# Product-key memory with a scan on one core: dense heads 3 and 7 in place of 6 and 7, sums over states in two halves of a PSUM bank, causal mask in bf16

**Profiler page.** One profiled execution on the slowest core, in us unless ns is written; L12 is line 12 of the kernel. 1 busy time (PEld: TensorE's weight loads), 2 busy tenths in 40 slices (PEclk: granted clock), 3 DMA queues, 4 the chain that ended last, 5 costly groups with the idle time before them and its releaser, 6 DMA issues.

```text
span 5406.1 us, 66079 instructions
## 1 busy us (share of the span) xinstructions
PE 3769.9 (70%) x16088; PEld 2291.1 (42%) x16088; DVE 3567.8 (66%) x12821; ACT 2953.1 (55%) x7782; POOL 3838.0 (71%) x3654
## 2 busy tenths in 40 slices
PE   5345555668778867777788867777788846667766
PEld 2123333334445434445445534435445534444545
DVE  5687768877887687767777688767777745512211
ACT  4357545665565565575574565575575534434443
POOL 0377777777757677777777577777777777777773
PEclk6566666669879869868878868868879967878766
DMA  5244334342333343342343343342342222222220
GB/s 124 69 119 124 96 93 111 102 117 77 99 90 76 93 120 89 90 119 71 87 116 78 86 119 93 84 119 78 82 113 69 66 57 64 65 57 68 57 52 24
DMA packets 219537, 474.61 MB, mean 88 GB/s; under 512 B 76996, under 2 KB 89988, under 8 KB 218116
## 3 DMA queue, kind: packets, MB, share of 16 engines
q0 software_dynamic: 116736, 239.31, 17.4%
q1 hardware_dynamic: 102422, 231.08, 15.9%
HBM read 450.06 MB, written 20.05 MB: 87 GB/s over the span
## 4 chain that ended last, share of the span: by engine, by line
DVE 27%; PE 22%; POOL 21%; issue 14%; ACT 13%; DMA 2%; DVEq 1%; SPq 0%; POOLq 0%; ACTq 0%
POOL rows L684 21%; ACT rows L835 7%; PE small L1574 4%; DVE arena L1057 4%; PE wide L1542 3%; PE acc L1472 3%; PE s_bank L1484 2%; PE small L1558 2%; DVE arena L1046 2%; DVE arena L1040 2%; DVE hot_f L1224 2%; PE wide L1551 2%; DVE e_ring L1067 2%; PE wide L1410 1%; DVE rows L1306 1%
## 5 line engine op out<-in xcount | busy, mean ns | idle before, releaser
L684 POOL DMA_INDIRECT rows<-in_tables,row_i x3648 | 3837.5, 1052 | 1492.7 <-issue 1489.0
L835 ACT ACTIVATE rows<-rows,weight 128x128 f32<-128x128 f32 x3648 | 1088.9, 390 | 326.4 <-DMA rows<-in_tables,row_i 325.8
L1484 PE MATMUL s_bank<-turned_parts,select 128*128 128x384 bf16 x1920 | 480.8, 365 | 341.2 <-ACT e_ring L779 339.2
L1457 PE MATMUL ysum<-arena,fold 128*64 128x384 f32 x768 | 462.9, 696 | 272.6 <-DVE arena L1040 269.1
L1574 PEld LDWEIGHTS small<-rows,ident 128*128 128x128 f32 x3648 | 615.6, 261 | 58.0 <-issue 56.0
L1574 PE MATMUL small<-rows,ident 128*128 128x128 f32 x3648 | 628.6, 345 | 14.9 <-DVE rows L1306 14.7
L1472 PE MATMUL acc<-e_ring,t_ring 128*128 128x384 f32 x1280 | 601.6, 555 | 12.5 <-issue 12.5
L1306 DVE TENSOR_TENSOR rows<-rows 128x1024 f32<-128x1024 f32 x228 | 278.3, 1220 | 491.5 <-ACT rows L835 491.3
L1542 PE MATMUL wide<-k_t,q_t 64*128 64x512 f32 (+3 forms) x960 | 456.0, 594 | 94.4 <-issue 78.3
L1551 PE MATMUL wide<-ident,prob 128*128 128x128 f32 x1440 | 287.5, 346 | 312.6 <-ACT prob L821 312.0
L1067 DVE SCALAR_TENSOR_TENSOR e_ring<-m_bank,e_ring 128x384 f32<-128x384 f32 x640 | 352.0, 550 | 226.5 <-ACT e_ring L779 101.5
(11 more groups left out here) (175 smaller groups left out, 5672.4 us busy)
## 6 DMA issues: line engine op xcount, KB each, us to landing
b_ring<-bc_rows SPq DMA_DIRECT2D x192, 384.0 KB
c_ring<-bc_rows SPq DMA_DIRECT2D x192, 384.0 KB
rows<-in_tables,row_i POOLq DMA_INDIRECT x3648
t_ring<-in_dense_tables SPq DMA_DIRECT2D x160, 256.0 KB
bc_rows<-bc_f SPq DMA_DIRECT2D x48, 384.0 KB
arena<-in_x SPq DMA_DIRECT2D x11, 1024.0 KB, 9.9
arena<-in_x SPq DMA_DIRECT2D x3, 896.0 KB, 12.9
out<-out_s SPq DMA_DIRECT2D x36, 32.0 KB
```

The lines of the kernel that those rows point to most:

```text
L684: nc.gpsimd.indirect_dma_start(rows[:, i % SLOTS, j, :], None, tables, bass.IndirectOffsetOnAxis(ap=row_i[:, g % AHEAD, at:at + 1], axis=0 ...
L835: last = nc.scalar.mul(rows[:, at, j, :], rows[:, at, j, :], weight[:, g % AHEAD, h, j:j + 1])
L1457: nc.tensor.matmul(ysum[DIM:P, 0:CH], fold[:], cy_r[u % 2], start=(p == 0), stop=(p == PAIRS - 1)).then_inc(y_summed, 1)
L1484: mm = nc.tensor.matmul(s_bank[:, 0:CH], select[:, c, :], turned_parts[:, n % 2, d, i, :], start=(i == 0), stop=(i == 2))
```

**Starting point.**

| what | value |
|---|---|
| median of 3 runs | 5416.41 us |
| the profiled execution's own time | 5407.95 us |
| its span | 5406.1 us |
| busy: TensorE matmul, VectorE, ScalarE, GpSimd | 70%, 66%, 55%, 71% |
| mean granted TensorE clock | 0.765 |
| the chain that ended last | VectorE 27%, TensorE 22%, GpSimd 21%, issue 14%, ScalarE 13%, DMA 2% |
| indirect DMAs issued by GpSimd | 3648 (228 heads of 16) |

**Task.**

```python
# recurrence: h[t] = lam[t] * h[t-1] + b[t] u[t] sqrt(1 - lam[t]^2 + 1e-6), for each channel and state
_, h = jax.lax.associative_scan(combine, (lam, bu), axis=1)
y = jnp.einsum('bln,blnd->bld', c, h)                 # sum over the 64 states
return jax.nn.gelu(skip, approximate=False) * y @ W_out.T
...
kv_scores, indices = _pk(x, Wq_pk, pk_keys)           # the best 16 of 64 x 64 keys, for token and head; softmax
k = jnp.einsum('bnhk,bnhkd->bnhd', kv_scores, keys_table[ind])
v = jnp.einsum('bnhk,bnhkd->bnhd', kv_scores, values_table[ind])
sim = jnp.einsum('bihd,bjhd->bhij', q, k)
sim = jnp.where(causal, sim, neg)
attn = jax.nn.softmax(sim, axis=-1)
out = jnp.einsum('bhij,bjhd->bhid', attn, v)
```

**Change tried.** It does five things. The dense heads become 3 and 7, so that each of the second and the fourth step of a tile has one gathered head; the groups of three in which row numbers are worked out become 0 to 2 and 4 to 6 there. TensorE takes scan units in pairs: the even one goes into partitions 0 to 63 of `ysum`, the odd one into 64 to 127, and VectorE joins the halves once for each chunk, by a copy and an add. The products that TensorE sums have three slots in place of two. The causal mask is turned to bf16 once, and is added by a bf16 matmul. The padded input of the convolution holds one chunk in place of three, and VectorE carries its last three columns over.

```diff
+CY_SLOTS = 3
-DENSE_HEADS = (6, 7)
+DENSE_HEADS = (3, 7)
 def row_groups(g):
+    if dense_tile(g):
+        cuts = (-1, *DENSE_HEADS, HEADS)
+        return [heads for heads in (tuple(range(a + 1, b)) for a, b in zip(cuts, cuts[1:])) if heads]
...
-        causal = sb("causal", [P, P])
+        causal = sb("causal", [P, P], BF16)
-        upad = sb("upad", [P, LEN + TAPS - 1])
+        upad = sb("upad", [P, CH + TAPS - 1])
...
                 elif part == 1:
-                    scale("in", n, x_c[:, cols])
+                    if n:
+                        dve.wait_ge(convolved, TAPS * n)
+                        if n % CHUNKS:
+                            nc.vector.tensor_copy(upad[:, 0:TAPS - 1], upad[:, CH:]).then_inc(history, 1)
+                        else:
+                            nc.vector.memset(upad[:, 0:TAPS - 1], 0.0).then_inc(history, 1)
+                        dve.wait_ge(history, n)
+                    scale("in", n, x_c)
...
-                    ring_free(dve, y_summed, u - 1)
-                    nc.vector.tensor_tensor(cy_r[u % 2], hs_r[u % 2], c_ring[:, u // 2 % 2, u % 2, :], ALU.mult
+                    ring_free(dve, y_summed, u - CY_SLOTS + 1)
+                    nc.vector.tensor_tensor(cy_r[u % CY_SLOTS], hs_r[u % 2], c_ring[:, u // 2 % 2, u % 2, :], ALU.mult
...
             def gate_rows(n):
                 dve.wait_ge(y_summed, (n + 1) * PAIRS)
-                nc.vector.tensor_tensor(gy, gate[:, cols_of(n)], ysum[DIM:P, 0:CH], ALU.mult).then_inc(gated, 1)
+                nc.vector.tensor_copy(gy, ysum[0:DIM, 0:CH]).then_inc(joined, 1)
+                dve.wait_ge(joined, 2 * n + 1)
+                nc.vector.tensor_tensor(gy, gy, ysum[DIM:P, 0:CH], ALU.add).then_inc(joined, 1)
+                dve.wait_ge(joined, 2 * n + 2)
+                nc.vector.tensor_tensor(gy, gate[:, cols_of(n)], gy, ALU.mult).then_inc(gated, 1)
...
                 u = unit_at(j, LAG)
-                if u is not None:
-                    n, p = divmod(u, PAIRS)
+                if u is not None and u % 2:
+                    n, p = divmod(u - 1, PAIRS)
                     pe.wait_ge(cy_ready, u + 1)
                     if p == 0:
                         ring_free(pe, gated, n)
-                    nc.tensor.matmul(ysum[DIM:P, 0:CH], fold[:], cy_r[u % 2], start=(p == 0),
-                                     stop=(p == PAIRS - 1)).then_inc(y_summed, 1)
+                    for side in range(2):
+                        nc.tensor.matmul(ysum[DIM * side:DIM * side + DIM, 0:CH], fold[:],
+                                         cy_r[(u - 1 + side) % CY_SLOTS], start=(p == 0), stop=(p == PAIRS - 2)
+                                         ).then_inc(y_summed, 1)
...
-                nc.tensor.matmul(wide_flat[:, n - P:n], ident[:], causal[:], start=False, stop=True
+                nc.tensor.matmul(wide_flat[:, n - P:n], ident_b[:], causal[:], start=False, stop=True
                                  ).then_inc(wide_use.filled, 1)
```

More of the change, by code:

```diff
@@ L381, in program @@
         carry = sb("carry", [P, PAIRS])
-        arena = sb("arena", [P, 12 * CH])
+        arena = sb("arena", [P, 13 * CH])
         x2 = arena[:, 0:64 * VARS].rearrange("p (t v) -> p t v", v=VARS)
@@ L387, in ring @@
             return [arena[:, (first + i) * CH:(first + i + 1) * CH] for i in range(n)]
-        lam_r, v_r, z_r, hs_r, cy_r = ring(0, 3), ring(3, 3), ring(6, 2), ring(8, 2), ring(10, 2)
+        lam_r, v_r, z_r, hs_r, cy_r = ring(0, 3), ring(3, 3), ring(6, 2), ring(8, 2), ring(10, CY_SLOTS)
         b_ring = sb("b_ring", [P, 2, 2, CH])
@@ L458, in program @@
         raw_a, *sp = [prob[:, i * PAIRS:(i + 1) * PAIRS] for i in range(5)]
+        causal_f = prob[:, 512:512 + P]
         fourier_in = sem("fourier_in")
@@ L475, in program @@
         convolved = sem("convolved")
+        history = sem("history")
         u_copied = sem("u_copied")
@@ L491, in program @@
         y_summed = sem("y_summed")
+        joined = sem("joined")
         gated = sem("gated")
@@ L517, in program @@
         loads = [
-            (ident[:], ident_d), (fold[:], fold_d), (causal[:], causal_d), (wqpk_s, w_qpk), (keys_s, keys),
+            (ident[:], ident_d), (fold[:], fold_d), (causal_f, causal_d), (wqpk_s, w_qpk), (keys_s, keys),
             (win[:, 0, :], w_in[:, 0:DIM]), (win[:, 1, :], w_in[:, DIM:]), (win[:, 2, :], w_in[:, DIM:]),
@@ L729, in front @@
                     full(("in", n, "proj"))
-                    nc.scalar.copy(upad[:, TAPS - 1:][:, cols_of(n)], wide[:, 1, 0:CH]).then_inc(u_copied, 1)
+                    nc.scalar.copy(upad[:, TAPS - 1:], wide[:, 1, 0:CH]).then_inc(u_copied, 1)
                     ring_free(act, gated, n - CHUNKS + 1)
@@ L963, in _ @@
             setting(nc.vector.tensor_copy(ident_b[:], ident[:]))
+            setting(nc.vector.tensor_copy(causal[:], causal_f))
             grid = [KEYS, KEYS, KEYS]
@@ L998, in front @@
             def front(n, part):
-                cols, u = cols_of(n), u_t[:, n % 2, :]
+                u = u_t[:, n % 2, :]
                 if part == 0:
@@ L1002, in front @@
                 elif part == 1:
-                    scale("in", n, x_c[:, cols])
+                    if n:
[6 more added lines that the diff above has]
+                    scale("in", n, x_c)
                 elif part == 2:
                     dve.wait_ge(u_copied, n + 1)
-                    lo = n % CHUNKS * CH
-                    nc.vector.tensor_scalar(u, upad[:, lo:lo + CH], cw[:, 0:1], cb[:, 0:1],
+                    nc.vector.tensor_scalar(u, upad[:, 0:CH], cw[:, 0:1], cb[:, 0:1],
                                             ALU.mult, ALU.add).then_inc(convolved, 1)
@@ L1011, in front @@
                         dve.wait_ge(convolved, TAPS * n + k)
-                        nc.vector.scalar_tensor_tensor(u, upad[:, lo + k:lo + k + CH], cw[:, k:k + 1],
+                        nc.vector.scalar_tensor_tensor(u, upad[:, k:k + CH], cw[:, k:k + 1],
                                                        u, ALU.mult, ALU.add).then_inc(convolved, 1)
@@ L1105, in _ @@
             groups = range(2 * HEADS)
-            last_two = slice(DENSE_HEADS[0], DENSE_HEADS[-1] + 1)
+            dense_two = slice(DENSE_HEADS[0], DENSE_HEADS[-1] + 1, DENSE_HEADS[-1] - DENSE_HEADS[0])
             def half_of(k):
@@ L1124, in find_a @@
                         apart[:].rearrange("p d s k -> p s d k"),
-                        sims[:].rearrange("p (s h) k -> p s h k", s=2)[:, :, last_two, :],
-                        top_v[:].rearrange("p (s h) j -> p s h j", s=2)[:, :, last_two, 0:1].broadcast_to(by_side),
+                        sims[:].rearrange("p (s h) k -> p s h k", s=2)[:, :, dense_two, :],
+                        top_v[:].rearrange("p (s h) j -> p s h j", s=2)[:, :, dense_two, 0:1].broadcast_to(by_side),
                         ALU.subtract))
@@ L1234, in counts @@
                 d = len(DENSE_HEADS)
-                after(nc.vector.tensor_scalar(flags[:], cand[:, last_two, :], LOWEST, None, ALU.is_equal))
+                after(nc.vector.tensor_scalar(flags[:], cand[:, dense_two, :], LOWEST, None, ALU.is_equal))
                 for a in range(5):
@@ L1429, in front @@
             def front(n, part):
-                cols = cols_of(n)
                 if part == 0:
@@ L1440, in front @@
                     free_wide(("in", n, "proj"))
-                    project(0, slice(DIM, P), win[:, 0, :], x_c[:, cols])
-                    project(1, slice(0, P), win[:, 1:3, :], x_c[:, cols]).then_inc(wide_use.filled, 1)
+                    project(0, slice(DIM, P), win[:, 0, :], x_c)
+                    project(1, slice(0, P), win[:, 1:3, :], x_c).then_inc(wide_use.filled, 1)
                 else:
@@ L1564, in row_sum @@
                 if dense_head(g, h):
-                    n, d = g // 3, h - DENSE_HEADS[0]
+                    n, d = g // 3, DENSE_HEADS.index(h)
                     pe.wait_ge(acc_copied, DENSE_UNITS.index((n, d)) + 1)
@@ L1675 @@
 SERIES = (17, 15, 13, 11, 9, 7, 5, 3)
-SETUP_STEPS = 19 + len(SERIES)
+SETUP_STEPS = 20 + len(SERIES)
 def dft_table():
```

**Estimate beforehand.** GpSimd's issue of gathers was to bound the kernel almost everywhere. Taking 100 us of waits and about 15 us behind the last gather off 5416 us gave about 5300 us, range 5225 to 5395.

**Effect.** New time over old: 0.9937, so faster.

The changed kernel took 5380.20 us, the median of 4 runs (5377.84 to 5390.43), beside 5416.26 us for the kernel before: a ratio of 0.9937, with a 95% interval of 0.9925 to 0.9950. It is faster by 36 us (0.7%) where 116 us (2.1%) were forecast; the time lies in the range given, near its upper end.

A forecast was written before the change was run, and what follows sets the result against it.

The forecast's parts named there:

- What bounds the kernel: Whole kernel: GpSimd's issue of 3648 gathers, about 4930 us from 212 us on, with some 185 us of waits.
- The tail: Behind the last gather: the last gathered head moves from third to fourth step, taking about 15 of 75 us.
- TensorE's relief: Scan sums and mask: about half of 463 us and most mask matmul time go, shortening steps where GpSimd waits.
- The step that failed: GpSimd's waits in dense tiles: uneven steps take two thirds away, 100 us.
- the reasoning on play: Between slot free and rows wanted: about 5 us with demand 2, 2, 2, 0, some 24 with 2, 1, 2, 1.
- The strongest way to the other side: Steps where GpSimd waits: VectorE and ScalarE set them, gathers stretch 1%, about 5440 us; chance of slower 0.06.

**Why the prediction was right on the side and wrong on the size.**

The gain of 36 us was made by the move of the dense heads. With the dense heads moved to 3 and 7 alone, the kernel took 0.9939 of the time before, and the whole change 0.9937. With all the rest and the heads left at 6 and 7 it took 1.0002 (0.9992 to 1.0011), so that the rest is worth less than 5 us. GpSimd's idle time fell by 22 us and the work behind the last gather by 17 us, while the gathers became 12 us longer.

What bounds the kernel: right in the main. It was to be GpSimd's issue of gathers almost everywhere. The 212 us ahead of the first gather, 3648 gathers, pauses of 0.30 us between them, waits and the work behind the last gather make up the span. The waits were put at 185 us, 30 of them ahead of the tiles with dense heads (tile 6 and later, "dense tiles" below); added up from the trace they are 170 us, 16 of them ahead. So the 154 us in the dense tiles, out of which the gain was to come, were sized rightly.

The tail: right. That the last gathered head moves from the third step of a tile to the fourth was to take 15 of the 75 us behind the last gather; 17 were taken.

TensorE's relief: right in amount, wrong in worth. It was to shorten the steps in which GpSimd waits for a slot (one of three buffers, each for the gathered rows of one head). 252 us of matmul time went, and the parts that relieve TensorE moved nothing when they were made alone (220 us less busy, 1.0002 of the time before). TensorE was left idle longer, at a lower granted clock (a mean of 0.749 in place of 0.765), and its f32 matmuls on the gathered rows take 351 ns in place of 345.

The step that failed: that two thirds of GpSimd's waits in the dense tiles, 100 us, would go, because the long waits came from too little play between three slots and an uneven demand of 2, 2, 2, 0 heads. Those waits fell by 22 us, from 154 to 132. The waits of 30 us were read as a matter of order, but they were mostly a matter of pace: in the kernel before a tile took 138 to 165 us in the first heavy stretch (tiles 7 to 10), more than the 130 us that its six heads of gathers need (6 x 16 x 1.355 us), so GpSimd gets as far ahead as the slots allow and then waits, in whichever step. With heads 3 and 7 one wait in a tile, of 9 to 33 us, became two, of 2 to 23 us, and the tiles took as long as before (302.7 us for two in place of 298.7). A fourth slot, with heads 3 and 7, left that stretch's pace at 529.3 us where it was 529.5, though it brought the whole kernel from 0.9937 to 0.9876 of the time before. Where the tiles are lighter the reasoning on play did hold: the waits after 2100 us fell from 73 to 38 us.

The strongest way to the other side, that VectorE and ScalarE and not the slots set those steps, was in the main the right mechanism, put down only as a rival and with a rise in time that did not come. (With gathers 1% longer that way was to give 5440 us; 1% of their 3837.5 us makes it 5454. They became 0.3% longer.) Taking 226 us of work off VectorE (the marks and rank sums of the dense heads left out) brought the changed kernel's ratio from 0.9937 to 0.9821: of 70 us, 33 are waits in the dense tiles, 5 earlier waits and 31 gathers that took less long each. Taking 260 us off ScalarE (4 of 16 rows not weighed) brought it to 0.9840, with 38 us fewer waits in the dense tiles. 640 fewer matmuls in the dense path left it at 0.9935, but that took only 43 us off TensorE's busy time. What hinted at it ahead of time: in the stretch from 1500 to 1600 us the kernel before had VectorE busy 84 of 100 us while GpSimd was at 56 and TensorE at 75. The row has the busy times of TensorE's matmuls, its weight loads, VectorE, ScalarE and GpSimd, in this order.

```profile
1500.00:1600.00 100.00, 74.85 (x261) 44.45 (x262) 84.47 (x259) 70.65 (x174) 55.52 (x51) 0.65 0.33 89
```

What stays open is what sets the two waits of about 20 us that none of the runs with heads 3 and 7 changed by more than 3 us, one in tile 7 and one in tile 9. In the first VectorE is busy for 16.45 of 18.98 us, and no run took work off VectorE there. In the second, where the plan has the first chunk of a later sequence prepared, TensorE is busy for 18.27 of 22.34 us, and with the 640 matmuls fewer the wait was 20.3 us in place of 23.2; that TensorE paces this one is possible, but not shown.

**What to carry to other kernels.**

When a producer waits for a free buffer, first compare the length of a whole period on the consumer's side with the producer's own: where the consumer's is longer, neither order nor one more slot changes the pace, and a slot only lets the producer get further ahead (35 us here, over the whole kernel). Then take work off the engines that carry the consumer's chain, here ScalarE and VectorE; 220 us off TensorE alone, the busiest on the page beside GpSimd, were worth nothing. And behind a producer that works to the end, look at which item comes last: moving the last head's place gave 17 us.

**What the runs showed of the hardware.**

A gather's issue on GpSimd takes longer beside some of VectorE's work. Two stretches of the changed kernel, busy time of each engine (TensorE's matmuls and weight loads, VectorE, ScalarE, GpSimd) and number of its instructions:

```profile
1450.00:1560.00 110.00, 76.85 (x293) 47.79 (x292) 95.78 (x348) 66.62 (x157) 70.68 (x66) 0.61 0.32 92
4700.00:5300.00 600.00, 383.78 (x1915) 277.78 (x1916) 117.82 (x174) 260.21 (x759) 458.94 (x463) 0.75 0.20 58
```

With VectorE busy for 95.78 of 110 us a gather took 1.07 us (70.68 / 66), with 117.82 of 600 it took 0.99 (458.94 / 463). The 717 gathers beside whose first 0.94 us no VectorE instruction ran took 0.943 us on average, all 3648 took 1.055: over the kernel some 410 us, an estimate (0.112 x 3648). It depends on the instruction. The 122 gathers that had only the reduction `nmax<-wide` beside them, which reads PSUM, and the 57 that had only a search for maxima with one input in SBUF (`top_v<-sims`) took 0.944 us. The 117 that had only the adding of halves (`rows<-rows`, an f32 operation with two inputs in SBUF) took 1.30 us. The 351 with the scan's product with its c rows beside them, another one with two inputs in SBUF, took 1.23 us. With 226 us less VectorE work, nearly all of it with two inputs in SBUF, the gathers took 31 us less in all. The Trainium skill, page "SBUF — State Buffer", section "Who interferes with whom", says that a VectorE instruction with two SBUF inputs contends with a GpSimd instruction that reads SBUF. The trace agrees with it (1.30 us beside such an operation, 0.944 beside one with one input, 0.943 beside none), if a gather, which takes its row numbers from SBUF, counts as one that reads it; where the two meet is not shown.

Two f32 matmuls that write different halves of a bank's partitions overlap: 768 of them took 238.4 us in place of the 462.9 that they took into one half. The Trainium skill, page "TensorEngine Tiling (Array Packing)", section "Key Properties", says that different tiles can run matmuls in parallel; the trace agrees, with a factor of 1.94.

Less work on TensorE lowered its granted clock: from 0.765 to 0.749 with 252 us less busy, and to 0.734 with 640 matmuls fewer still (means over the kernel). What was left took longer each, so that a group of 117 us less (487.8 to 370.9) made 43 us less in all.
